# Lowest and highest similarity of 1,024 tokens: taken over 16 rows of 128 tokens and spread by a small matmul, where 16 matmuls first spread all similarities

**Profile.** How to read it: one execution, slowest core, us unless ns; L and a number is a source line. 1 busy time by engine, 2 the same in 40 slices (tenths; PEclk the granted TensorE clock), 3 DMA queues, 4 the chain that set the end, 5 groups by cost and what they waited for, 6 DMA issues and landing times.

```text
span 251.3 us, 5830 instructions; the slowest of 8 cores (246.6 to 251.3 us)
## 1 busy us (share of the span) xinstructions
PE 222.1 (88%) x2131; PEld 175.8 (70%) x2131; DVE 185.0 (74%) x620; ACT 157.9 (63%) x431; POOL 104.0 (41%) x148
## 2 busy tenths in 40 slices
PE   0584999899999999999999996399998989999695
PEld 0334688688888888888887874387666877859663
DVE  4268838887888989999898874459935999626912
ACT  3135449888888899888889852097848303543210
POOL 0050508989598648978653003100051440420400
PEclk9996899999999999999999999799999999999955
DMA  6999362024220272212000002100000000000000
GB/s 126 276 264 298 114 148 77 10 68 141 91 86 1 83 209 69 65 63 62 7 1 3 4 0 66 71 4 0 3 0 0 0 3 1 0 3 0 3 0 21
DMA packets 7875, 15.33 MB, mean 61 GB/s; under 512 B 1440, under 2 KB 4768, under 8 KB 7840
## 3 DMA queue, kind: packets, MB, share of 16 engines
q1 hardware_dynamic: 7840, 14.89, 20.7%
HBM read 14.75 MB, written 0.13 MB: 59 GB/s over the span
## 4 chain that ended last, share of the span: by engine, by line
PE 62%; DVE 16%; ACT 7%; issue 5%; DMA 4%; POOL 4%; SPq 1%; POOLq 0%; DVEq 0%
PE psT L1552 10%; PE psOK L1491 9%; PE psOK L1499 8%; PE psOK L1566 6%; PE psS L1536 5%; DMA arena<-wk 4%; PE psS L1749 3%; PE psOK L1749 2%; PE psT L1749 2%; PE psOK L1574 2%; DVE arena L1318 2%; PE psOK L1587 2%; DVE stat L932 2%; PE psS L1772 2%; PE psT L1468 2%
## 5 line engine op out<-in xcount | busy, mean ns | idle before, releaser
L741 ACT ACTIVATE arena<-arena 128x256 f32<-128x256 f32 x112 | 55.5, 500 | 0.7 <-DVE arena L1040 0.7
L1040 DVE CUSTOM_DVE_ANT_0 arena<-psS,arena 128x256 f32<-128x256 f32 x128 | 46.5, 419 | 4.0 <-issue 4.0
L529 POOL TENSOR_TENSOR cl<-arena,ch 128x256 fp32r<-128x256 f32 x32 | 24.8, 807 | 38.8 <-DVE ch L986 38.8
L749 ACT COPY arena<-psT 128x512 f32<-128x512 f32 x64 | 33.7, 578 | 2.4 <-PE psT L1552 2.4
L1552 PE MATMUL psT<-cst,arena 128*128 128x128 f32 x256 | 33.3, 273 | 0.5 <-ACT arena L749 0.5
L1552 PEld LDWEIGHTS psT<-cst,arena 128*128 128x128 f32 x256 | 29.2, 140 | 3.1 <-ACT arena L749 0.8
L1468 PE MATMUL psT<-cst,arena 128*128 128x128 f32 x32 | 7.2, 391 | 18.6 <-DVE arena L944 10.4
L741 ACT ACTIVATION_READ_ACCUMULATOR arena<-arena 128x1 f32 x112 | 21.5, 192 | 0.0
L592 POOL TENSOR_TENSOR arena<-arena,cst 128x256 f32<-128x256 f32 x16 | 9.8, 615 | 28.1 <-DVE arena L1046 27.9
L1566 PE MATMUL psOK<-arena 128*32 128x128 f32 x512 | 20.6, 279 | 0.0
L1499 PE MATMUL psOK<-wvh,ch 128*128 128x256 f32 x64 | 19.9, 310 | 0.0
(11 more groups left out here) (242 smaller groups left out, 564.9 us busy)
## 6 DMA issues: line engine op xcount, KB each, us to landing
arena<-ctx_tail SPq DMA_DIRECT2D x8, 512.0 KB, 3.9
win_then_head<-mask_head SPq DMA_DIRECT2D x8, 384.0 KB, 4.3
arena<-mask_tail SPq DMA_DIRECT2D x8, 256.0 KB, 7.3
X<-x SPq DMA_DIRECT2D x4, 256.0 KB, 6.3
win_then_head<-winT SPq DMA_DIRECT2D x1, 1024.0 KB, 12.6
arena<-wqkv SPq DMA_DIRECT2D x1, 768.0 KB, 4.5
late_weights<-woutT SPq DMA_DIRECT2D x1, 512.0 KB, 16.1
arena<-wq SPq DMA_DIRECT2D x1, 256.0 KB, 7.2
```

The costliest lines, as they stand in the source:

```text
L529: low_part = pool.tensor_tensor(cl[h][:, c, cols], ctx_t[h][:, c, cols], ch[h][:, c, cols].bitcast(F32), ALU.subtract)
L741: act.activation(SM[g % 2][:, k, :], SM[g % 2][:, k, :], ACT.Exp, bias=least(g, k), scale=-1.0, accum_out=sums[:, g % 4, k:k + 1]).then_in ...
L749: act.copy(PT[g % 2][:, 2 * h:2 * h + 2].rearrange("p k t q -> p (k t q)"), psT[h][:, :]).then_inc(pt_ready, 1)
L1040: dve.tensor_tensor_reduce(SM[g % 2][:, k, :], ps_s[k][:, TAIL * (g % 2):TAIL * (g % 2) + TAIL], msk_b[s % 2][:, TAIL * j:TAIL * j + TAIL] ...
```

**Timings so far.**

| what | before |
|---|---|
| time, median of 3 (lowest to highest) | 252.43 us (252.18 to 253.0) |
| the profiled execution: time | 253.1 us |
| its span on the slowest core (all cores) | 251.3 us (246.6 to 251.3) |
| mean granted TensorE clock, by core | 0.955 to 0.972 |
| busy: TensorE, VectorE, ScalarE, GpSimd | 88%, 74%, 63%, 41% |
| L1382 and L1383, the two reductions, each | 1.14 and 1.13 us |
| L1896, the eight large transposes of the softmax, start | 238.28 us |
| L1909 and L1912, the weighted sums | 239.64 to 244.3 us |
| L1921, the projection | 2.08 us from 246.55 us |

**Task.**

```python
def _L0_ffn_ref(x, g_info, W_qkv, W_proj, b_proj):   # H = 16 heads of 16, REG = 5
    ...
    q_n = q_pure / jnp.linalg.norm(q_pure, axis=-1, keepdims=True)     # q without the first REG tokens
    qg_n = q_g / jnp.linalg.norm(q_g, axis=-1, keepdims=True)
    sim = (qg_n[None, None] * q_n).sum(-1).mean(-1)
    sim = (sim - sim.min()) / (sim.max() - sim.min())                  # lowest and highest over all batches
    pos = sim > 0.9
    logits = jnp.einsum('bqhd,bkhd->bhqk', q * scale, k)
    ...                                          # softmax over the tokens of the query's own class
x = x + _L0_xattn_ref(_layernorm(x), ctx_1024, ctx_1024, mask, ...)
x = x + _L0_attn_ref(_layernorm(x), ...)
x = x + _L0_ffn_ref(_layernorm(x), ...)
```

**Patch.**

`both3` holds the 8 group columns twice, the second time negated, so one matmul gives 16 rows: each group's similarities for its 128 tokens and the same with the sign turned. The minimum of each row is taken over its 118 counted tokens, put on the diagonal of a 16 x 16 tile (`spread16`), and one matmul with ones copies these 16 numbers to all partitions; a reduction over each half of eight gives the lowest and the negated highest. The core's own 128 tokens alone are still spread, by one matmul. GpSimd, which prepares the constants, writes a smaller `mean3` and three more small tiles.

```diff
-        mean3 = view(2 * G, P)
+        mean3, ones3, both3 = view(P), view(P), view(2, 2 * G)
+        least16, spread16 = view(1), view(2, 2 * G)
...
-        ps_sim = psOK[:, :].rearrange("p (b s) -> p b s", b=B)
+        ps_own = psOK[:, 0:P].rearrange("p (b s) -> p b s", b=OWN_B)
+        ps_both = psK[0:4 * G, 0:P].rearrange("p (b s) -> p b s", b=2)
+        ps_ends = psK[:, P:P + 4 * G].rearrange("p (e q) -> p e q", e=2)
...
-            pool.tensor_copy(mean3, blk.unsqueeze(2).broadcast_to([P, 2 * G, P])).then_inc(c3_ready, 1)
+            pool.tensor_copy(mean3, blk[:, 0:1].broadcast_to([P, P])).then_inc(c3_ready, 1)
+            pool.tensor_copy(both3[:, 0], blk).then_inc(c3_ready, 1)
+            pool.tensor_scalar(both3[:, 1], blk, -1.0, None, ALU.mult).then_inc(c3_ready, 1)
+            pool.memset(ones3, 1.0).then_inc(c3_ready, 1)
...
             dve.wait_ge(simb_mm, 1)
-            low, high, far = (mm_s[:, k:k + 1] for k in range(3))
-            dve.tensor_reduce(low, ps_sim[:, :, REG:], AX.XY, ALU.min).then_inc(mask_step, 1)
-            dve.tensor_reduce(high, ps_sim[:, :, REG:], AX.XY, ALU.max).then_inc(mask_step, 1)
-            dve.wait_ge(mask_step, 2)
-            dve.tensor_scalar(far, high, low, 0.9, ALU.subtract, ALU.mult).then_inc(mask_step, 1)
+            dve.tensor_reduce(least16[0:4 * G], ps_both[:, :, REG:], AX.XY, ALU.min).then_inc(mask_step, 1)
+            dve.wait_ge(mask_step, 1)
+            dve.tensor_scalar(spread16[0:4 * G].rearrange("p e q -> p (e q)"), ident[0:4 * G, 0:4 * G], least16[0:4 * G], None,
+                              ALU.mult).then_inc(mask_step, 1)
+
+            low, negative_high, far = (mm_s[:, k:k + 1] for k in range(3))
+            dve.wait_ge(simb_mm, 3)
+            dve.tensor_reduce(mm_s[:, 0:2], ps_ends, AX.X, ALU.min).then_inc(mask_step, 1)
             dve.wait_ge(mask_step, 3)
+            dve.tensor_scalar(far, negative_high, low, -0.9, ALU.add, ALU.mult).then_inc(mask_step, 1)
+            dve.wait_ge(mask_step, 4)
 
             positive = na_neg[:, :, REG:]
             dve.wait_ge(reg_ready, 2)
-            dve.tensor_scalar(positive, ps_sim[:, 0:OWN_B, REG:], low, far, ALU.subtract, ALU.is_gt).then_inc(mask_step, 1)
-            dve.wait_ge(simb_mm, 2)
+            dve.tensor_scalar(positive, ps_own[:, :, REG:], low, far, ALU.subtract, ALU.is_gt).then_inc(mask_step, 1)
             dve.tensor_scalar(posq, ps_simq, low, far, ALU.subtract, ALU.is_gt).then_inc(mask_step, 1)
-            dve.wait_ge(mask_step, 5)
+            dve.wait_ge(mask_step, 6)
...
             pe.wait_ge(ratio_ready, 1)
-            for k in range(2 * G):
-                mm = pe.matmul(psOK[:, GT // 2 * k:GT // 2 * k + GT // 2], mean3[:, k, :], ratio, start=True, stop=True)
-            mm.then_inc(simb_mm, 1)
+            pe.matmul(ps_both.rearrange("p b s -> p (b s)"), both3.rearrange("p e q -> p (e q)"), ratio, start=True, stop=True
+                      ).then_inc(simb_mm, 1)
+            pe.matmul(psOK[:, 0:P], mean3, ratio, start=True, stop=True)
             for b in range(OWN_B):
                 ...
             mm.then_inc(simb_mm, 1)
+
+
+            pe.wait_ge(mask_step, 2)
+            pe.matmul(ps_ends.rearrange("p e q -> p (e q)"), ones3[0:4 * G, :], spread16[0:4 * G].rearrange("p e q -> p (e q)"),
+                      start=True, stop=True).then_inc(simb_mm, 1)
```

More of the change, by code:

```diff
@@ L654, in _ @@
             pool.wait_ge(ones_ready, G + 1)
-            pool.tensor_copy(mean3, blk.unsqueeze(2).broadcast_to([P, 2 * G, P])).then_inc(c3_ready, 1)
+            pool.tensor_copy(mean3, blk[:, 0:1].broadcast_to([P, P])).then_inc(c3_ready, 1)
+            pool.tensor_copy(both3[:, 0], blk).then_inc(c3_ready, 1)
+            pool.tensor_scalar(both3[:, 1], blk, -1.0, None, ALU.mult).then_inc(c3_ready, 1)
+            pool.memset(ones3, 1.0).then_inc(c3_ready, 1)
             pool.memset(hs2, 0.0).then_inc(c3_ready, 1)
             pool.memset(reg_big, 0.0).then_inc(c3_ready, 1)
-            pool.wait_ge(c3_ready, 3)
+            pool.wait_ge(c3_ready, 6)
             for k in range(2):
@@ L1276, in _ @@
             dve.wait_ge(qg_step, 3)
-            dve.wait_ge(c3_ready, 6)
+            dve.wait_ge(c3_ready, 9)
             dve.tensor_tensor(qgs.rearrange("p c k h -> p c (k h)"), hs2.rearrange("p c k h -> p c (k h)"),
@@ L1869, in _ @@
             pe.wait_ge(ratio_ready, 1)
-            for k in range(2 * G):
-                mm = pe.matmul(psOK[:, GT // 2 * k:GT // 2 * k + GT // 2], mean3[:, k, :], ratio, start=True, stop=True)
-            mm.then_inc(simb_mm, 1)
+            pe.matmul(ps_both.rearrange("p b s -> p (b s)"), both3.rearrange("p e q -> p (e q)"), ratio, start=True, stop=True
+                      ).then_inc(simb_mm, 1)
+            pe.matmul(psOK[:, 0:P], mean3, ratio, start=True, stop=True)
             for b in range(OWN_B):
                 for a in range(2):
-                    own = (ident[0:SIMROWS, 0:S], reg_big), (ratio[0:SIMROWS, S * b:S * b + S], mean3[:, 0, 0:1])
+                    own = (ident[0:SIMROWS, 0:S], reg_big), (ratio[0:SIMROWS, S * b:S * b + S], mean3[:, 0:1])
                     for j, (lhs, rhs) in enumerate(own):
```

**Effect.** The edit saved 1.6% of the run time.

| what | before | after |
|---|---|---|
| time, median | 252.43 us (252.18 to 253.81) | 248.69 us (248.18 to 248.93) |
| ratio, 95% interval | | 0.9836 (0.9800 to 0.9871) |
| span of the slowest core in the profiled execution | 251.3 us | 246.8 us |
| mean granted TensorE clock, by core | 0.955 to 0.972 | 0.965 to 0.976 |
| from the start of the ratio to the class comparison, every core | 5.01 us | 2.65 us |

The change took 3.7 us off the median.

The account below looks back on a forecast made before the run. The prediction took the serial stretch up to the class comparison to bound every core; 252.4 us less 2.8 for the shorter chain and 0.5 for a later clock fall gave 249.1 us, range 246.8 to 250.4, 8 times in 10.

Parts of the forecast that it names:

- The stretch is serial: Slowest core, first spreading matmul to comparison, 4.56 us: softmax, transposes, weighted sums and projection wait for that comparison on every core.
- The new chain of six steps: Matmul 0.3 us, 118-column pass 0.35, tiny product 0.2, hop and ones matmul 0.4, 16-column reduction 0.2, factor 0.21, plus gaps.
- the hop to TensorE with the matmul of ones: Step of the new chain between the tiny product and the reduction over 16 columns, put at 0.4 us.
- Neither the score transposes on TensorE nor GpSimd's constants gate the chain: Score transposes, ready some 0.3 us ahead of their reader, don't gate the comparison's earlier start; neither does GpSimd's preparation.
- The 56 idle transposes: On TensorE before the large softmax transposes: start only 1.4 us earlier, end near 234.6 us; large ones wanted near 235.5 us.
- The clock falls a little later, worth 0.5 us: TensorE's narrower idle gap before the large transposes lets the clock fall later in the work, giving some 0.5 us more.
- it holds through sums and projection with one chance in four: Clock never falls: weighted sums save about 1.6 us, projection about 1, ending near 247 us; one chance in four.
- The sum: Likeliest case for the whole kernel: 252.4 - 2.8 - 0.5 = 249.1 us.
- The way to a slower kernel: Clock falls before the idle transposes: 12.5 us for 6.28, large transposes held up 5.3, about 255 us; slower: chance 0.03.

**Why the time fell by more than the shorter chain, and where the forecast missed.**

The kernel went from 252.43 to 248.69 us, ratio 0.9836 (0.9800 to 0.9871). The forecast was 249.1 us, within 246.8 to 250.4. The main cause, as the traces of the last stage show, is the shorter serial chain from the similarity ratio to the class comparison, 5.01 to 2.65 us on every core; the second, almost as large, is that TensorE kept its 2.4 GHz clock through the weighted sums, 4.73 to 2.88 us on the slowest core.

*The stretch is serial, and all behind it moves with it.* Right as far as the clock stayed the same. From the comparison to the large softmax transposes it took 7.53 us before and 7.54 after; the whole shift arrived there.

*The new chain of six steps takes about 1.8 us, so the comparison comes 2.75 us earlier.* The mechanism was right, the size wrong: from its first matmul the chain took 2.21 us, and the gain was 2.35. The term that was too small is the hop to TensorE with the matmul of ones, put at 0.4 us, which took 0.79 from the end of the product on VectorE to the next reduction. With the matmul of ones moved ahead of the 16 small products for the queries, the same step took 0.49 us, so 0.30 us was that they stand ahead of it in TensorE's order. With the old spreading products alone put back the chain grew by 1.98 us: what was saved is mostly TensorE's 16 instructions, and little of it VectorE's two passes, for in their place came a second trip between the engines.

*Neither the score transposes on TensorE nor GpSimd's constants gate the chain.* Right, narrowly: the transposes were done 0.19 us ahead of their reader, and the constants were written near 155 us, 70 us ahead of their use. With the matmul of ones moved ahead they became the gate, the reader waited 0.34 us, and the 0.30 us gained was lost again.

*The 56 idle transposes, dense work on TensorE whose result nobody reads, start 1.4 us earlier, end near 234.6 us and leave TensorE free for the large softmax transposes, wanted near 235.5.* Right in what follows from it: they started 1.17 us earlier and ended at 234.88 us, and the large ones started at 235.67.

*The clock falls a little later, worth 0.5 us; it holds through sums and projection with one chance in four.* The way was right, a narrower gap and a later fall, but the 0.5 us, for which the forecast gave no working, is the term that failed. On all eight cores the clock fell behind the weighted sums or in their last 0.43 us, which gave 1.85 us on the slowest core; the projection there stayed at 1.2 GHz, 2.11 us as before, and only on one core of eight did it run at 2.4 GHz throughout. What the runs show instead of a small delay is that most cores either lose the clock in the weighted sums or keep it through them, and that how many keep it depends on how long TensorE idles between the idle transposes and the large ones. With 12 fewer idle transposes in the changed kernel the idle time went back from 0.72 to 1.83 us, six of eight cores lost the clock at about the start of the weighted sums, and the time rose to 250.88 us, ratio 0.9936 (0.9915 to 0.9956). With 18 more idle transposes in the kernel before, and nothing of the change, the idle time was 0.19 us and four cores of four kept 2.4 GHz to the end of the projection; the stage from the ratio to the final addition shrank from 22.03 to 22.93 us to 20.1. The Trainium skill, page "TensorE: Matmul & The Clock Gate", section "What's actually happening", says that the low clock is the default and activity releases it; the trace agrees, with 1.00 through the dense idle transposes and, in the kernel before, 0.50 from 3.1 to 4.6 us behind them.

*The sum.* 3.3 us was forecast in all. The chain gave 0.4 less and the clock 1.35 more than written, which makes the 4.22 us seen between the two slowest cores from the ratio to the final addition. The two misses pull apart, and of these 4.22 us only 3.74 arrived in the median; the rest was lost ahead of this stage (see below). So it is in part luck that 249.1 us lies so near to 248.69.

*The way to a slower kernel: short waits in the new chain bring the clock down before the idle transposes.* It didn't happen. TensorE waited 0.81 us for the ratio just before the chain, as before, and inside the chain no more than some 0.2 us, and the clock stood at 1.00 until behind the weighted sums.

What stays open: at 0.72 us of idle time two cores with busy times equal to 0.01 us differed in their clock, and three of eight lost it when the old products were put back. Nor does the least idle time keep the clock for certain: of eight cores whose clock stood at 0.81 and on which the idle transposes ran right up to the large ones, three fell to 0.50 within the weighted sums. The Trainium skill, page "TensorE: Matmul & The Clock Gate", section "What's actually happening", says that the activity monitor's intervals run freely and are not started by the kernel. A fall at different distances on cores with the same instructions (3.1 to 4.6 us behind the last idle transpose in the kernel before) agrees with it, but no run here set that phase, so it is not shown. No run gave the changed kernel more idle transposes, so what closing its last 0.72 us is worth was not measured.

Open too is why less than the stage's gain arrived in the time. Averaged over cores the stage became 4.10 us shorter, the span of a core 3.5 us (249.1 to 245.6). The ratio started on average at 223.5 to 223.9 us in the three profiles of kernels with the old chain, and at 223.8 to 224.8 us in the five with the new one. The difference is there within the first 30 us, where nothing of the change runs: ScalarE's third pass over the first block's queries started on average at 26.7 to 27.1 us in the three and at 27.3 to 27.7 us in the five. GpSimd's new constants, written near 155 us, are too late to be its cause. As the cores of one profile lie up to 4 us apart at that point, it may still be chance.

**What to carry to other kernels.**

When two long passes over data that was copied to all partitions are replaced by passes over few rows and a second trip between engines, price the trip and what stands ahead of it in the other engine's order: here it ate 0.4 us of 2.75. Filler work that keeps TensorE's clock has a fixed length, chosen for the wait that it covers. Whatever shortens or lengthens that wait changes the idle time left at its end, and this can be worth nearly as much as the change itself (1.85 of 4.22 us). When each core alone can lose the clock, judge by the share of cores that keep it: ten more idle transposes in the old kernel helped the average core by 0.5 us and the slowest by nothing.

**What the runs showed of the hardware.**

With 1.06 us of idle time behind 7.4 us of dense transposes TensorE's granted clock fell to 0.50 within the weighted sums on 7 of 8 cores, although eight large transposes and some of the weighted sums had run since; the fall came 3.2 to 3.8 us behind the last idle transpose. With 0.58 to 0.72 us of idle time 4 of 28 cores lost it there, and three more in the last 0.65 us of the sums. With 0.19 us the clock outlived the same weighted sums, a wait of 1.09 us ahead of the projection, and the projection, which took 1.13 us for 2.08.

A matmul with 16 rows and 16 columns of data and its hop from VectorE and back took 0.49 us from the end of the product on VectorE to the start of the reader, with nothing ahead of it in TensorE's order, and 0.79 us with 16 one-column instructions ahead.
